# Attention 1's value products: split float32r on the whole array, or float32 in its column halves

**Profiler page.** How to read it: one execution, slowest core, us unless ns; L and a number is a source line. 1 busy time by engine, 2 the same in 40 slices (tenths; PEclk the granted TensorE clock), 3 DMA queues, 4 the chain that set the end, 5 groups by cost and what they waited for, 6 DMA issues and landing times.

```text
span 190.3 us, 3850 instructions; the slowest of 8 cores (189.3 to 190.3 us)
## 1 busy us (share of the span) xinstructions
PE 182.3 (96%) x1340; PEld 168.6 (89%) x1340; DVE 143.4 (75%) x276; ACT 134.4 (71%) x329; POOL 77.4 (41%) x83
## 2 busy tenths in 40 slices
PE   6999999999998999999999999999999999999991
PEld 6988899887796999999999999984879899989991
DVE  4457655698957696878989987898698969774583
ACT  4446698871679599976776776886689787975380
POOL 6499403820426300034163253046458644654101
PEclk9999999999999999999999999999999999999999
DMA  6599999802770009989999999999960000000001
GB/s 145 131 255 260 270 410 289 270 3 57 220 224 0 0 9 293 220 264 254 256 181 319 308 203 384 266 246 248 249 183 0 3 0 0 2 3 2 3 0 55
DMA packets 9669, 30.86 MB, mean 162 GB/s; under 512 B 1090, under 2 KB 5842, under 8 KB 6898
## 3 DMA queue, kind: packets, MB, share of 16 engines
q1 hardware_dynamic: 8754, 28.78, 53.2%
q0 software_dynamic: 384, 1.05, 4.4%
q10 hardware_dynamic: 512, 0.79, 1.6%
HBM read 26.14 MB, written 0.26 MB: 139 GB/s over the span
## 4 chain that ended last, share of the span: by engine, by line
PE 82%; ACT 7%; DVE 5%; issue 3%; POOL 1%; ACTq 0%; DVEq 0%; POOLq 0%
PE bank L493 27%; PE bank L837 11%; PE bank L614 7%; PE bank L515 6%; PE bank L959 4%; PE bank L389 3%; PE bank L721 3%; ACT ex L400 3%; PE bank L711 3%; PE bank L853 2%; PE bank L585 2%; PE bank L598 2%; PE bank L653 2%; PE bank L763 2%; ACT prob_hi L407 1%
## 5 line engine op out<-in xcount | busy, mean ns | idle before, releaser
L436 POOL TENSOR_TENSOR ex<-ex,row_inv 128x512 f32<-128x512 f32 x20 | 21.7, 1085 | 21.5 <-DVE row_inv L421 21.4
L493 PE MATMUL bank<-slots_sb,ring 128*128 128x128 f32 x256 | 29.9, 275 | 0.0
L493 PEld LDWEIGHTS bank<-slots_sb,ring 128*128 128x128 f32 x256 | 29.3, 192 | 0.0
L427 POOL TENSOR_TENSOR eo_s<-eo_raw,eo_s 128x256 fp32r<-128x256 f32 x7 | 8.3, 1187 | 44.5 <-ACT eo_s L1213 44.5
L837 PE MATMUL bank<-w_s,h_s 128*128 128x256 f32 x192 | 25.2, 287 | 0.1
L837 PEld LDWEIGHTS bank<-w_s,h_s 128*128 128x128 f32 x192 | 23.6, 191 | 0.4 <-DVE w_s L424 0.3
L1202 ACT ACTIVATE ex<-bank,small_sb 128x128 f32<-128x128 f32 x64 | 18.1, 382 | 4.8 <-PE bank L493 4.7
L424 DVE TENSOR_TENSOR w_s<-ring,w_s 128x1024 fp32r<-128x1024 f32 x16 | 19.5, 1219 | 1.0 <-ACT w_s L1148 1.0
L1148 ACT ACTIVATE w_s<-ring 128x1024 fp32r<-128x1024 f32 x16 | 17.0, 1061 | 2.6 <-PE bank L837 2.1
L400 ACT ACTIVATE ex<-bank,neg_max 128x256 f32<-128x256 f32 x32 | 14.9, 474 | 4.1 <-DVE neg_max L415 4.0
L614 PE MATMUL bank<-ex,v_pad 128*128 128x256 f32 x64 | 16.2, 380 | 0.2 <-ACT ex L1086 0.2
(11 more groups left out here) (225 smaller groups left out, 472.6 us busy)
## 6 DMA issues: line engine op xcount, KB each, us to landing
ring<-in_w SPq DMA_DIRECT2D x16, 1024.0 KB, 11.2
k_both<-k SPq DMA_DIRECT2D x8, 256.0 KB, 5.6
k_low<-k SPq DMA_DIRECT2D x8, 256.0 KB, 5.9
kv_raw<-in_w_kv SPq DMA_DIRECT2D x2, 768.0 KB, 12.2
sT_raw<-in_slotsT SPq DMA_DIRECT2D x1, 1024.0 KB, 6.8
slot_raw<-in_slots SPq DMA_DIRECT2D x1, 1024.0 KB, 15.8
b_sb<-in_b POOLq DMA_DIRECT2D x8, 128.0 KB, 8.1
ring<-in_w_q SPq DMA_DIRECT2D x1, 1024.0 KB, 15.1
```

The costliest lines, as they stand in the source:

```text
L436: nc.gpsimd.tensor_tensor(ex[:, u % 4, :, :], ex[:, u % 4, :, :], row_inv[:, u % 4, :].unsqueeze(2).to_broadcast([P, 2, N]), ALU.mult).the ...
L493: last = nc.tensor.matmul(dst, l, r, start=i == 0, stop=i == len(prods) - 1)
```

**Timings so far.**

- measured time: 200.91 us (200.74 to 200.92)
- span of the profiled execution: 190.3 us (the eight cores: 189.3 to 190.3)
- TensorE busy: 182.3 us (96%)
- VectorE busy: 143.4 us (75%)
- ScalarE busy: 134.4 us (71%)
- GpSimd busy: 77.4 us (41%)
- share of the chain that ended last: PE 82%, ACT 7%, DVE 5%, issue 3%, POOL 1%
- granted TensorE clock: 0.999 to 1.000 on all cores

**Computes.**

```python
def _L1_xattn_ref(x, cond, w_q, w_k, w_v, w_out, b_out):   # per core: x 256 x 256, cond 256 x 192
    N_HEADS = 16
    D_HEAD = 64
    ...
    q = (x @ w_q).reshape(B, SQ, N_HEADS, D_HEAD)
    k = (cond @ w_k).reshape(B, SKV, N_HEADS, D_HEAD)
    v = (cond @ w_v).reshape(B, SKV, N_HEADS, D_HEAD)
    attn = jnp.einsum('bqhd,bkhd->bhqk', q, k) * scale
    attn = jax.nn.softmax(attn, axis=-1)
    out = jnp.einsum('bhqk,bkhd->bqhd', attn, v).reshape(B, SQ, N_HEADS * D_HEAD)
    return out @ w_out + b_out
...
x = x + _L1_xattn_ref(_layernorm(x, axis=-1), ctx_768, ...)
x = x + _L1_ffn_ref(_layernorm(x, axis=-1), ...)
```

**Change tried.** The values stay in float32 (`v1`) and are copied out once, by ScalarE; the transposed probabilities are copied out once per head, unrounded, by ScalarE, into one of eight buffers. The value products are plain float32 matmuls whose weights are 64 columns wide and whose output is the head's own half of the bank's partitions; the two heads of a pair alternate. Pairs 0 and 1 come in turn 8, 2 and 3 in turn 12, 4 and 5 in turn 16, pair 6 in turn 18 and pair 7 in turn 20. VectorE makes both parts of the heads' outputs, and the output projections get turns of their own. The zeroing of the old wide values goes.

```diff
-    "vp0": (T0, 1, 1), "vp1": (T1, 1, 1), "zT": (Y, 1, 1),
-    "vp2": (O0, 1, 1), ... "vp3": (O1, 1, 1), ...
+    "vp0": (T0, 1, 0), "vp1": (T1, 1, 0), "zT": (Y, 1, 1),
+    "vp2": (O0, 1, 0), ... "vp3": (O1, 1, 0), ...
...
+        def act_head_prob(act, hd):
+            act.wait_ge(trans_ready, PAIRS + hd + 1)
+            if hd >= 8:
+                act.wait_ge(pv_done, U_HEAD1 + hd - 7)
+            nc.scalar.activation(prob1_of(hd), halves(bank(T0 + hd % 2)), ACT.Copy).then_inc(prob1_made, 1)
...
+        def pe_head_pair(pe, p):
+
+            if p < 2:
+                pe.wait_ge(g_hi, hi_of(("vp2", "vp3")[p]))
+            else:
+                pe.wait_ge(oT_lo_ready, p - 1)
+            pe.wait_ge(prob1_made, 2 * p + 2)
+            for t in range(NT):
+                for i in range(2):
+                    hd = 2 * p + i
+                    last = nc.tensor.matmul(bank(O0 + p % 2)[i * HD1:i * HD1 + HD1, 0:N], v1[:, t, hd * HD1:hd * HD1 + HD1],
+                                            prob1_of(hd)[:, t, :], start=t == 0, stop=t == NT - 1)
+                    if t == NT - 1:
+                        last.then_inc(pv_done, 1)
...
+            OUT_AT = (10, 11, 14, 15, 18, 19, 20, 22)
...
-                if 0 <= n - 5 < H:
-                    hd = n - 5
-                    p = hd // 2
-                    pe.wait_ge(prob_lo_ready, u - 5 - U_SLOT + 1)
...
-                    for k in range(NT):
-                        for i, (l, r) in enumerate(terms(v_hi[:, k, :], v_lo[:, k, :], prob_hi[:, hd % 2, k, :], prob_lo[:, hd % 2, k, :])):
-                            last = nc.tensor.matmul(bank(O0 + p % 2)[:, 0:N], l, r, start=hd % 2 == 0 and k == 0 and i == 0,
-                                                    stop=hd % 2 == 1 and k == NT - 1 and i == 2)
-                    last.then_inc(pv_done, 1)
-                if n >= 8 and n % 2 == 0:
-                    p = (n - 8) // 2
+                if n in (8, 12, 16):
+                    pe_head_pair(pe, (n - 8) // 2)
+                    pe_head_pair(pe, (n - 8) // 2 + 1)
+                if n in (18, 20):
+                    pe_head_pair(pe, (n - 6) // 2)
+                if n in OUT_AT:
+                    p = OUT_AT.index(n)
...
-        def act_heads1(act, p):
...
+        def dve_heads1(dve, p):
+
+            dve.wait_ge(pv_done, U_HEAD1 + 2 * p + 2)
+            at_least(dve, oproj_done, p - 1)
+            nc.vector.tensor_copy(oT_hi[:, p % 2, :], bank(O0 + p % 2)[:, 0:N]).then_inc(oT_hi_ready, 1)
+            dve.wait_ge(oT_hi_ready, p + 1)
+            dve_lo(oT_lo[:, p % 2, :], bank(O0 + p % 2)[:, 0:N], oT_hi[:, p % 2, :]).then_inc(oT_lo_ready, 1)
...
-            for name in ("vp0", "vp1", "zT"):
-                dve_task_lo(dve, name)
+            dve_task_lo(dve, "zT")
...
+            OT_AT = (9, 10, 13, 14, 17, 18, 19, 21)
...
-                if 0 <= n - 4 < H:
-                    dve_unit_lo(dve, u - 4)
...
+                if n in OT_AT:
+                    dve_heads1(dve, OT_AT.index(n))
```

More of the change, by code:

```diff
@@ L74 @@
     "kp0": (T0, 1, 1), "kp1": (T1, 1, 1), "rT": (G, 1, 1), "kp2": (O1, 1, 1), "kp3": (G, 1, 1),
-    "vp0": (T0, 1, 1), "vp1": (T1, 1, 1), "zT": (Y, 1, 1),
-    "vp2": (O0, 1, 1), "qa": (G, 0, 0), "qb": (T0, 0, 0), "qp1": (T1, 0, 0), "vp3": (O1, 1, 1), "qp2": (G, 0, 0), "qp3": (G, 0, 0),
+    "vp0": (T0, 1, 0), "vp1": (T1, 1, 0), "zT": (Y, 1, 1),
+    "vp2": (O0, 1, 0), "qa": (G, 0, 0), "qb": (T0, 0, 0), "qp1": (T1, 0, 0), "vp3": (O1, 1, 0), "qp2": (G, 0, 0), "qp3": (G, 0, 0),
 }
@@ L193, in xattn_ffn_kernel @@
         k1 = sb("k1", [P, 2, HP, N], F32R)
-        v1_hi = sb("v1_hi", [P, NT, HP, 3, HD1], F32R)
-        sb("beside_v1", [P, 2 * NT * A1 - 3 * NT * HP * HD1], F32)
+        v1 = sb("v1", [P, NT, A1], F32)
+        prob1 = sb("prob1", [P, 4, 2, N], F32)
+        assert NT * A1 == 8 * N
         kv_raw = sb("kv_raw", [KC, 2, 2, A1], F32)
@@ L238, in xattn_ffn_kernel @@
         h = ex[:, 0:2, :, :].rearrange("p a q n -> p (a q n)").rearrange("p (h s) -> p h s", s=S)
-        with nc.sbuf_tensor("v1_lo", [P, NT, HP, 3, HD1], F32R) as v1_lo:
+        with nc.sbuf_tensor("prob1_more", [P, 4, 2, N], F32) as prob1_more:
             pass
@@ L303, in xattn_ffn_kernel @@
         k_low_loaded = [sem("k_low0_loaded"), sem("k_low1_loaded")]
-        v1_hi_zero, v1_lo_zero = sem("v1_hi_zero"), sem("v1_lo_zero")
+        prob1_made = sem("prob1_made")
         q0_copied = sem("q0_copied")
@@ L384, in pe_unit_transposes @@
             pe.wait_ge(norm_ready, u - U_SLOT + 1)
-            at_least(pe, prob_lo_ready, u - U_SLOT - 1)
+            hd = u - U_HEAD1
+            if hd < 2:
+                at_least(pe, prob_lo_ready, u - U_SLOT - 1)
+            else:
+                pe.wait_ge(prob1_made, hd - 1)
             dst = halves(bank(T0 + u % 2))
@@ L407, in act_unit_hi, with prob1_of @@
             nc.scalar.activation(prob_hi[:, u % 2, :, :], halves(bank(T0 + u % 2)), ACT.Copy).then_inc(prob_hi_ready, 1)
+        def prob1_of(hd):
+            return (prob1, prob1_more)[hd // 4 % 2][:, hd % 4, :, :]
+        def act_head_prob(act, hd):
[3 more added lines that the diff above has]
+            nc.scalar.activation(prob1_of(hd), halves(bank(T0 + hd % 2)), ACT.Copy).then_inc(prob1_made, 1)
         def dve_unit_max(dve, u):
@@ L932, in pe_attention1 @@
                 if n == 3:
-                    pe.wait_ge(g_lo, lo_of("vp1"))
+                    pe.wait_ge(g_hi, hi_of("vp1"))
                     pe.wait_ge(q1_lo, FIRST_Q)
@@ L970, in pe_mix @@
         def pe_mix(pe):
-            pe.wait_ge(prob_lo_ready, PAIRS + H)
+            pe.wait_ge(prob1_made, H)
             pe_keep_clock(T0, 16)
@@ L1067, in act_hi @@
                 t, half = int(name[2]) % 2, int(name[2]) // 2
-                act.wait_ge(v1_hi_zero, 1)
-                nc.scalar.activation(v1_hi[:, t, half * HP // 2:(half + 1) * HP // 2, 0:3:2, :], src.rearrange(
-                    "p (h a d) -> p h a d", a=2, d=HD1), ACT.Copy).then_inc(g_hi, 1)
+                act.wait_ge(snT_lo_made, DT)
+                nc.scalar.activation(v1[:, t, half * 512:half * 512 + 512], src, ACT.Copy).then_inc(g_hi, 1)
                 return
@@ L1230, in act_experts @@
             act_split1(act, "wo")
-        def act_heads1(act, p):
-            act.wait_ge(pv_done, U_HEAD1 + 2 * p + 2)
-            at_least(act, oproj_done, p - 1 if p > 1 else 0)
-            nc.scalar.activation(oT_hi[:, p % 2, :], bank(O0 + p % 2)[:, 0:N], ACT.Copy).then_inc(oT_hi_ready, 1)
         def act_q_first(act, m):
@@ L1261, in act_attention1 @@
                 if 0 <= n - 4 < H:
-                    act_unit_hi(act, u - 4)
-                if n >= 7 and n % 2 == 1:
-                    act_heads1(act, (n - 7) // 2)
+                    act_head_prob(act, n - 4)
                 if n in (1, 2, 5, 6, 9, 10):
@@ L1334, in dve_task_lo @@
                 last = dve_lo(k1[:, 1, 2 * j:2 * j + 2, :], halves(src), k1[:, 0, 2 * j:2 * j + 2, :])
[L1335 to L1339, removed]
             last.then_inc(g_lo, 1)
@@ L1652, in _ @@
                 pool_lo(snT[:, 1, c, :], sT_raw[:, c, :], snT[:, 0, c, :]).then_inc(snT_lo_made, 1)
-            pool.wait_ge(snT_lo_made, DT)
-            nc.gpsimd.memset(v1_hi[:, :, :, 1, :].bitcast(F32), 0.0).then_inc(v1_hi_zero, 1)
             pool.wait_ge(o0_ready, 4)
@@ L1678, in _ @@
             pool.wait_ge(eo_part, E)
-            nc.gpsimd.memset(v1_lo[:, :, :, 1, :].bitcast(F32), 0.0).then_inc(v1_lo_zero, 1)
             pool_wo(pool, 0)
```

**Predicted.** The prediction took TensorE to bound Attention 1 once the pipeline is full. Gains of about 3 us there, 0.7 at the end and about 1 in filling, less 1.8 for the goes, net about 2.9: 198.0 us, range 195.6 to 200.6.

**After the run.** The kernel now needs 1.0% less time.

The changed kernel takes 199.18 us (median of five runs, 198.98 to 200.8) against 200.91 us before; the ratio is 0.9897 with a 95% interval from 0.985 to 0.9944. It is 1.7 us faster, and the interval holds 1.1 to 3.0 us.

The account below looks back on a forecast made before the run.

Parts of the forecast that it names:

- the saturated engine: In Attention 1, once the pipeline is full, TensorE was said to be the limit: busy 3.95 of 4.00 us, ScalarE 3.22.
- Whether the column halves overlap: Value products on TensorE: neighbouring passes in the two column halves were taken as likely to overlap, though no row showed it.
- 8.5 us in all: TensorE's value products for all heads: 32 slots plus five ends, against 11.4 us before for 16 heads.
- about 3 us from TensorE's 22 us of saturation: Attention 1 with the pipeline full: shorter value products were to take about 3 us off the time.
- The terms for VectorE: Attention 1: 0.7 us gained at the end without low parts, and about 1 us in the filling stretch.
- The charge for the goes: Three goes of four heads: each holds TensorE about 2 us while scores wait and ScalarE runs dry; 1.8 us lost.
- The way to the other side: Value products without overlap: TensorE gains 3.3 us of work, the end returns 0.7, about 203 us; chance of slower 0.12.

**Why the range held and the reason did not.**

**The main cause.** The kernel is 1.7 us faster (199.18 against 200.91 us, ratio 0.9897) because VectorE no longer subtracts a 128x512 low part for every head. With that subtraction alone cut from 512 to 16 columns in the kernel before, and all six TensorE products per head kept, the ratio was 0.9905 (195.77 against 197.49 us on that chip; the full change had 196.12). Attention 1, from its input's transposes to the loop's end, took 44.05 us before, 42.41 with that cut alone, and 42.40 with the whole change. The stretch in six combinations, in us, by the chain of waits (the change does the value products of four heads in one go in turns 8, 12 and 16, and of a pair in turns 18 and 20):

| value products | VectorE's subtractions in | out |
|---|---|---|
| six per head, a head in every turn | 44.05 (before) | 42.41 |
| column halves, a pair in every second turn | 45.60 | 41.91 |
| column halves, goes of four heads | 46.75 | 42.40 (the change) |

In the upper right cell they are cut to 16 columns, not out, and the four of the values stay; in the first row, as in the cell with 45.60, ScalarE still makes the outputs' high parts. Taking VectorE's work away gains 1.6 to 4.4 us in every row. Giving TensorE less to do gains 0.5 us at best (42.41 to 41.91), and costs 1.6 and 2.7 us while VectorE keeps its work.

**What bounds the kernel.** The prediction called TensorE the saturated engine, from a chain that runs on it from 150.4 to 172.3 us with few breaks and from a row in which TensorE is busy 3.95 of 4.00 us (161 to 165 us) and ScalarE 3.22. The same row has VectorE at 3.84, which the prediction did not weigh: two engines were nearly full, not one. The chain was there, but the breaks were what mattered. In the trace before, the filling turns (the first ones, before all stages have work) and the loop's end ran over the subtraction and its row maxima; with the subtraction cut, the filling part, up to the transposes of turn 8, fell from 18.24 to 17.76 us and the rest from 25.81 to 24.65. Only then was TensorE the limit throughout: the chain of waits lay on it but for 0.1 of 42.41 us.

**Whether the column halves overlap.** The two heads of a pair write to different halves of the array's columns. That matmuls in the two halves overlap was taken as likely, and it holds. With both heads of a pair in one half, a go of four heads took 3.60 us and not 1.88, and the kernel 202.95 us against 196.12. The prediction reckoned one pass at the end of each go without a partner and 8.5 us in all; it was 7.7, since the passes start two at a time. With the matmuls reordered head by head a go still took 1.93 us. There the second head's first passes must have started ahead of later ones of the first, since one half starts a pass only every 0.22 us (3.60 us for 16). The Trainium skill, page "TensorE: Matmul & The Clock Gate", section "The mechanism", has TensorE pull weight loads ahead of matmuls in flight but start the matmuls themselves in strict program order; the second half of that differs from this trace, and the trace decides.

**The step that failed: "about 3 us from TensorE's 22 us of saturation", less 1.8 us for the goes.** The prediction took the 3 us by which the value products shrink off the time, and charged 1.8 us for goes of four heads that hold TensorE while scores wait. This net gain of 1.2 us was not there: the whole change and VectorE's relief alone end the stretch within 0.01 us of each other. Beside VectorE's relief the shorter products are worth 0.5 us in single pairs (42.41 to 41.91), and the goes take it back (42.40). With TensorE's relief alone the kernel took 199.14 us against 197.49, slower. Removed busy time was counted as removed time, although TensorE and VectorE were nearly equally full. By the trace of that run, shorter value products that come in bunches make TensorE wait for VectorE in the short turns (3.2 us in five waits, against 0.7 in two before) and VectorE for scores in the long ones (4.8 us against 2.7). That 1.2 us is also the distance from the predicted 198.0 us to the measured 199.18; that the range held owes something to luck, since two terms, each too large, mostly cancelled.

**The terms for VectorE.** The prediction gave 0.7 us at the loop's end and 1 us in the filling turns, 1.7 together. The sum is what was measured with the subtraction alone cut, 1.64 us of the stretch and 1.72 of the time, but split otherwise: 0.48 in the filling and 1.16 behind it. The agreement of the sum is partly luck too.

**The charge for the goes.** 1.8 us for three goes of four heads was too much on its own. With the pairs in turns of their own the stretch took 41.91 us, 0.49 less than with the goes. That is the goes' cost less what they save: eight pairs leave eight switches of 0.2 us to 128-column matmuls (a projection of 0.67 us for 0.47), three goes and two pairs leave five, and they take 7.7 us where eight pairs take 8.1.

**The way to the other side.** Without overlap the prediction had about 203 us, 2.1 us over the time before (its terms, 3.3 us more work less 0.7 us at the end, add up to 2.6); measured was 5.5 us over (202.95 against 197.49). The direction was right, the size was not: all 6.9 us of longer passes reached the end, as the goes and pairs stand whole on the chain.

**The span that grew.** The profiled span went from 190.3 to 196.9 us while the time fell. The experts' code, in 75 to 132 us, was granted 1.00 of the 2.4 GHz in the one and 0.81 in the other, and Attention 1 began 8.6 us later (140.81 against 132.19 us); the time of the unchanged kernel was 192.19, 197.49 and 200.91 us on three occasions. The Trainium skill, page "TensorE: Matmul & The Clock Gate", section "Seeing it yourself", has a peak-current limiter that takes a whole die to 13/16 of the clock. Its figure agrees with this trace, 0.81 on the profiled core; that the limiter was the cause, no run here shows.

**What to carry to other kernels.**

Where two in-order engines take turns and both are nearly full (3.95 and 3.84 of 4.00 us here), relief on the busier one can be worth nothing until the other is relieved too: make the two reliefs one at a time before crediting either. Shorter work that comes in bunches can cost more than it saves (1.55 us here). Compare traces by a stretch at an equal granted clock, and not by the whole span when the clocks differ.

**What the runs showed of the hardware.**

- A float32 pass of 256 columns with 64 columns of weights runs beside one in the other column half at almost no extra time: 16 passes in 1.88 us in two halves, in 3.60 us in one.
- The overlap does not need the two halves to alternate in the program: head by head it was 1.93 us.
- The four-matmul part of an output projection takes 0.67 us behind the 64-column products and 0.47 us behind 128-column ones.
- The granted clock in the experts was 1.00, 0.86 and 0.81 in three executions, and the unchanged kernel took 192.19, 197.49 and 200.91 us (medians) on three occasions.
